# Layer norms applied by ScalarE with a scale and a bias per partition, in the projections and the feed-forward of a hybrid layer

### What does this kernel compute?

```python
def _layernorm(x, axis=-1, eps=1e-05):
    m = jnp.mean(x, axis=axis, keepdims=True)
    v = jnp.var(x, axis=axis, keepdims=True)
    return (x - m) / jnp.sqrt(v + eps)
...
    x = x + _L0_attn_a_ref(_layernorm(x, axis=-1), ...)   # gated linear recurrence
    x = x + _L0_ffn_ref(_layernorm(x, axis=-1), ...)      # token-shift feed-forward
    x = x + _L0_attn_b_ref(_layernorm(x, axis=-1), ...)   # attention with relative positions
    x = x + _L0_ffn_ref(_layernorm(x, axis=-1), ...)      # the same feed-forward
```

### What does the change do?

ScalarE applies the norm, VectorE makes the bias.

VectorE's four instructions `(x - mean) * rstd` go. In their place VectorE makes one small tile, `shift = -mean * rstd` (128 x 4), and ScalarE makes `x * rstd + shift`, four activations of 128 x 256 with scale and bias per partition. Where ScalarE does it in its order: in `project` the feed-forward's norm behind the xin copies, ln1's in front of the square root, ln3's at the end of the round; in `finish` behind the tanh of r, in front of the conversions of f_xk and f_xr.

```diff
--- before.py
+++ after.py
@@ -138,11 +138,12 @@
         self.mv = [m.sb(f"{tag}_mv{c}", [P, NT, 2]) for c in range(2)]
         self.ve = [m.sb(f"{tag}_ve{c}", [P, NT]) for c in range(2)]
         self.rstd = [m.sb(f"{tag}_rstd{c}", [P, NT]) for c in range(2)]
+        self.shift = [m.sb(f"{tag}_shift{c}", [P, NT]) for c in range(2)]
         self.gap = m.sb(f"{tag}_gap", [P, 1])
         self.xn = [m.sb(f"{tag}_xn{c}", [P, NT, D]) for c in range(2)]
 
-        self.stats_done, self.rstd_done, self.norm_done, self.tr_ready, self.tr_copied = m.sems(" ".join(
-            f"{tag}_{n}" for n in "stats_done rstd_done norm_done tr_ready tr_copied".split()))
+        self.stats_done, self.rstd_done, self.shift_done, self.norm_done, self.tr_ready, self.tr_copied = m.sems(" ".join(
+            f"{tag}_{n}" for n in "stats_done rstd_done shift_done norm_done tr_ready tr_copied".split()))
         if low:
             self.tr_low, = m.sems(f"{tag}_tr_low")
 
@@ -162,12 +163,18 @@
         pool.wait_ge(self.rstd_done, u * 2 + 1)
         pool.tensor_tensor(self.rstd[c][:], self.ve[c][:], minus_half[:], ALU.pow).then_inc(self.rstd_done, 1)
 
-    def dve_apply(self, dve, u, c, src):
+    def dve_shift(self, dve, u, c):
 
         dve.wait_ge(self.rstd_done, u * 2 + 2)
+        dve.scalar_tensor_tensor(self.shift[c][:], self.mv[c][:, :, 0], -1.0, self.rstd[c][:], ALU.mult, ALU.mult)\
+           .then_inc(self.shift_done, 1)
+
+    def act_apply(self, act, u, c, src):
+
+        act.wait_ge(self.shift_done, u + 1)
         for t in range(NT):
-            dve.tensor_scalar(self.xn[c][:, t, :], src[:, t, :], self.mv[c][:, t, 0:1],
-                              self.rstd[c][:, t:t + 1], ALU.subtract, ALU.mult).then_inc(self.norm_done, 1)
+            act.activation(self.xn[c][:, t, :], src[:, t, :], ACT.Identity, bias=self.shift[c][:, t:t + 1],
+                           scale=self.rstd[c][:, t:t + 1]).then_inc(self.norm_done, 1)
 
     def pe_transpose(self, pe, u, c, banks, ident, free):
 
@@ -521,6 +528,8 @@
                     for o in range(NF):
                         act.activation(xin[:, o, :], bank[2 + o][:], ACT.Identity, bias=v["b_in"][:, o:o + 1])\
                            .then_inc(xin_done, 1)
+                if on[1]:
+                    ffn.ln.act_apply(act, u - 1, 1 - c, xb[1 - c])
                 if on[2]:
                     ln3.act_copy(act, u - 2, c, bank[0:2], lt[:, 0])
                 if on[0]:
@@ -561,6 +570,8 @@
                     ffn.act_k(act, u - 1)
                     ffn.act_r(act, u - 1)
                     ffn.act_high(act, u - 1, 2)
+                if nxt >= 1:
+                    ln1.act_apply(act, u + 1, 1 - c, xl[1 - c])
                 if on[0]:
                     act.wait_ge(z_done, u + 1)
                     act.activation(zz[:], zz[:], ACT.Sqrt).then_inc(sq_done, 1)
@@ -577,7 +588,10 @@
                     act.wait_ge(f_ready, u - 1)
                     wait_pos(act, f_stored, (u - 2) * 64)
                     act.activation(fh[:], bank[0][0:32, :], ACT.Identity, bias=bfar[:]).then_inc(fh_done, 1)
-
+                if on[1]:
+                    ln3.act_apply(act, u - 1, 1 - c, xb[1 - c])
+
+            ln1.act_apply(act, 0, 0, xl[0])
             ln1.act_copy(act, 0, 0, bank[2:4], lnt[:, 0])
             rounds(act, body)
 
@@ -613,7 +627,7 @@
                     dve.wait_ge(xin_done, u * 2 * NF + 2 * NF)
                     dve.tensor_tensor(xin2[:, 1], xin[:], xin2[:, 0], ALU.subtract).then_inc(xin_lo, 1)
                 if on[1]:
-                    ffn.ln.dve_apply(dve, u - 1, 1 - c, xb[1 - c])
+                    ffn.ln.dve_shift(dve, u - 1, 1 - c)
                 if on[2]:
                     ln3.dve_low(dve, u - 2, bank[0:2], lt)
                 if on[0]:
@@ -633,7 +647,7 @@
                 if nxt >= 1:
                     dve.wait_ge(x_loaded[1 - c], (b + c) * 16 + 16)
                     ln1.dve_stats(dve, u + 1, 1 - c, xl[1 - c])
-                    ln1.dve_apply(dve, u + 1, 1 - c, xl[1 - c])
+                    ln1.dve_shift(dve, u + 1, 1 - c)
                 if on[0]:
                     dve.wait_ge(sq_done, u + 1)
                     dve.wait_ge(xg_done, u + 1)
@@ -668,7 +682,7 @@
                                 bv[:].rearrange("p (r h d) -> p r h d", r=NPR, h=HP), ALU.add)
                         ins.then_inc(vv_done, 1)
                 if on[1]:
-                    ln3.dve_apply(dve, u - 1, 1 - c, xb[1 - c])
+                    ln3.dve_shift(dve, u - 1, 1 - c)
                 if on[0]:
                     for h in range(2):
                         dve.wait_ge(y_ready, u * 2 + h + 1)
@@ -682,7 +696,7 @@
             dve.wait_ge(consts_set, 4)
             dve.wait_ge(x_loaded[0], 16)
             ln1.dve_stats(dve, 0, 0, xl[0])
-            ln1.dve_apply(dve, 0, 0, xl[0])
+            ln1.dve_shift(dve, 0, 0)
             ln1.dve_low(dve, 0, bank[2:4], lnt)
             rounds(dve, body)
 
@@ -1298,7 +1312,9 @@
             act.wait_ge(w_loaded, w_all)
             split_weights(act, None, w32, w, w_copied, w_split, None, act)
 
+            ffn.ln.act_apply(act, 0, 0, xb[0])
             ffn.act_input(act, 0, 0)
+            ffn.ln.act_apply(act, 1, 1, xb[1])
             ffn.act_high(act, 0, 0)
             ffn.act_high(act, 0, 1)
 
@@ -1309,6 +1325,8 @@
                 ffn.act_high(act, u, 2)
                 wait_pos(act, ffn.rv_done, u * 2)
                 ffn.act_r(act, u)
+                if nxt >= 2:
+                    ffn.ln.act_apply(act, u + 2, c, xb[(s + 2) % 4])
                 if nxt >= 1:
                     ffn.act_high(act, u + 1, 0)
                     ffn.act_high(act, u + 1, 1)
@@ -1333,10 +1351,10 @@
 
             x3_of(0, 0, 0, 0, 0)
             x3_of(1, 0, 1, 1, 0)
-            ffn.ln.dve_apply(dve, 0, 0, xb[0])
+            ffn.ln.dve_shift(dve, 0, 0)
 
             ffn.dve_mix(dve, 0, 0, 0)
-            ffn.ln.dve_apply(dve, 1, 1, xb[1])
+            ffn.ln.dve_shift(dve, 1, 1)
 
             def body(u, b, c, s, gen, nxt):
                 if nxt >= 2:
@@ -1344,7 +1362,7 @@
                 if nxt >= 1:
                     ffn.dve_mix(dve, u + 1, b + c, 1 - c)
                 if nxt >= 2:
-                    ffn.ln.dve_apply(dve, u + 2, c, xb[(s + 2) % 4])
+                    ffn.ln.dve_shift(dve, u + 2, c)
                 ffn.dve_out(dve, u, xb[s])
 
             rounds(dve, body)
```

### Where does the old version spend its time?

The page is one execution under the profiler, slowest core; times in us unless marked ns, Lnnn a source line. Parts: engine busy times, 40 slices in busy tenths (PEclk is TensorE's granted clock), DMA queues, the critical chain, the costliest instruction groups (busy, mean ns, idle before and its releaser), DMA issues. The chain is left out here.

```text
span 6620.6 us, 143729 instructions
## 1 busy us (share of the span) xinstructions
PE 5703.3 (86%) x58240; PEld 2965.5 (45%) x58240; DVE 4571.7 (69%) x5773; ACT 4049.9 (61%) x5618; POOL 4475.0 (68%) x4756
## 2 busy tenths in 40 slices
PE   5888888876999999999999999999999999997666
PEld 3444444442444444444444444444444444443444
DVE  6888888875666666666666666666666666666999
ACT  4555455544666666766666666666667666665333
POOL 3444444436777777877777777777777777774766
PEclk8988888887999999999999999999999999998778
DMA  1222222226767667667666766666766677663232
GB/s 54 74 63 78 78 69 69 78 82 188 209 212 212 206 209 211 208 208 213 211 206 211 211 206 211 210 212 206 213 208 210 207 212 210 208 209 111 89 96 73
DMA packets 835593, 1100.95 MB, mean 166 GB/s; under 512 B 69936, under 2 KB 780660, under 8 KB 834932
## 3 DMA queue, kind: packets, MB, share of 16 engines
q1 hardware_dynamic: 834932, 1091.77, 54.4%
HBM read 568.20 MB, written 523.23 MB: 165 GB/s over the span
## 5 line engine op out<-in xcount | busy, mean ns | idle before, releaser
L1052 DVE TENSOR_REDUCE at_mx_sb<-at_mx 128x2 f32<-128x1024 f32 x2048 | 2508.4, 1225 | 1539.8 <-PE at_mx L1123 1539.8
L981 ACT ACTIVATE at_p<-at_st 128x1024 f32<-128x1024 f32 x2048 | 2095.6, 1023 | 1120.2 <-PE at_st L1094 1120.2
L957 POOL TENSOR_TENSOR at_pos<-at_win,at_one 128x384 f16<-128x384 f32 x2048 | 1691.6, 826 | 865.6 <-DMA at_win<-scr_tab 863.6
L959 POOL TENSOR_TENSOR at_pos<-at_win,at_pos 128x384 f16<-128x384 f32 x2048 | 1870.9, 914 | 160.4
L1157 PE MATMUL at_o<-at_p,at_v 128*32 128x256 f32 x16384 | 1229.7, 389 | 0.1
L976 ACT ACTIVATE at_tab<-at_tab_bank 128x384 f32<-128x384 f32 x2048 | 1002.9, 490 | 345.7 <-PE at_tab_bank L1135 315.4
L1110 PE MATMUL at_mx<-at_k,at_q 55*128 55x128 f16 (+3 forms) x6912 | 882.1, 296 | 171.0 <-DVE at_mx_sb L1052 138.7
L1094 PE MATMUL at_st<-at_ident_h,at_pos 128*128 128x128 f16 x11264 | 965.1, 219 | 0.0
L1083 PE MATMUL at_st<-at_q,at_k 55*128 55x512 f16 (+3 forms) x6912 | 841.7, 295 | 0.0
L1135 PE MATMUL at_tab_bank<-at_wt,at_q 51*128 51x384 f16 x2048 | 675.0, 330 | 140.6 <-ACT at_tab L976 110.7
L1094 PEld LDWEIGHTS at_st<-at_ident_h,at_pos 128*128 128x128 f16 x11264 | 748.0, 98 | 21.7 <-issue 3.7
(11 more groups left out here) (180 smaller groups left out, 6422.4 us busy)
## 6 DMA issues: line engine op xcount, KB each, us to landing
scr_tab<-at_tab SPq DMA_DIRECT2D x1024, 384.0 KB, 3.5
at_win<-scr_tab SPq DMA_DIRECT2D x1024, 384.0 KB, 4.1
at_k<-scr_k SPq DMA_DIRECT2D x768, 64.0 KB, 2.9
scr_v<-pj_vp SPq DMA_DIRECT2D x32, 1024.0 KB, 5.3
at_v<-scr_v SPq DMA_DIRECT2D x128, 256.0 KB, 3.1
pj_xl<-in_x SPq DMA_DIRECT2D x32, 512.0 KB, 6.2
scr_x<-pj_xb SPq DMA_DIRECT2D x32, 512.0 KB, 3.0
at_q<-scr_q SPq DMA_DIRECT2D x256, 64.0 KB
```

The costliest lines, as they stand in the source:

```text
L957: pool.tensor_tensor(part[:, 0:TW], src[:], one[:].to_broadcast([P, TW]), ALU.mult).then_inc(tab_hi, 1)
L959: pool.tensor_tensor(part[:, LO:WW], src[:], part[:, 0:TW], ALU.subtract).then_inc(tab_lo, 1)
L981: act.activation(pt[s % PTS][:], st[s % 2][:], ACT.Exp).then_inc(exp_done, 1)
L1052: dve.tensor_reduce(mx[i // NT][:, kh, i % NT::NT], mx_bank[:].rearrange("p (hh c) -> p hh c", hh=HP), AX_X, ALU.max, negate=True).then_in ...
```

### How long did it take before?

| | |
|---|---|
| median of 3 runs | 6,623.69 us (6,620.48 to 6,625.03) |
| the profiled execution's own time | 6,622.72 us, span 6,620.6 us |
| busy share of the span: PE, DVE, ACT, POOL | 86%, 69%, 61%, 68% |
| `project`: one round (start of GpSimd's f_xk at 699.76 and at 744.18) | 44.42 us |
| of it busy, in 300 to 900 us: PE, DVE, ACT, POOL | 82%, 84%, 51%, 43% |
| `finish`: one round (start of f_xr on VectorE at 6244.34 and at 6261.40) | 17.06 us, with DVE busy throughout |
| in a round of `finish`: POOL f_xk remainder | 2.57 us (2.13 in `project`) |
| 12 k products of TensorE | 3.61 us |
| 8 transposes of TensorE, two copies of ScalarE after them | 1.09 us, 1.09 us |

### What did the forecast say?

VectorE was taken to bound the last stage, chains across engines the first. 6,624 us less 80 (last stage) and 66 (first stage) gave about 6,478 us, 8 times in 10 between 6,425 and 6,560.

### What happened to the run time?

New time over old: 1.0116, so slower.

The changed kernel takes 6,702.33 us (median of 4 runs, 6,694.32 to 6,706.55) against 6,623.64 us before: a ratio of 1.0116 with a 95% interval of 1.0101 to 1.0131. It is 79 us slower; 6,478 us were forecast.

The account below looks back on a forecast made before the run.

Parts of the forecast that it names:

- the wait for the root: First stage: ScalarE's square root follows ln1's apply and ends at 713.6, where the norm ended at 712.83; a loss of 0.9 us.
- 66 us forecast as gained there: First stage, 34 rounds of 44.4 us: a net gain of 2.0 us a round, 66 us in all.
- The apply was estimated at 1.4 us: ScalarE's four activations of 256 columns, estimated at 1.4 us from 1.06 us for 1,024 columns.
- a gain of 2.9 us: First stage: earlier feed-forward statistics (1.36) and its norm shrinking from 3.40 to 1.4; some 2.9 us remain after later xin copies.
- ScalarE's 2.7 us later copies: First stage: ScalarE's xin copies come behind ln3's apply, about 2.7 us later, set against the gains.
- the mechanism: Last stage: VectorE, never idle, loses its norms; ScalarE's in-order chain then sets the next f_diff, 2.6 us a round sooner.
- not 80: Last stage: 2.6 us a round over 31 rounds, a gain of 80 us.
- That the attention stage stays as it is: The attention stage, between the first and last stages, was to stay unchanged.
- The strongest case for a slower kernel: First stage: ScalarE's in-order waits all land, gains don't; 34 x 6.6 = 224 us lost against 80, 6,768 us; slower 0.07.

### Why was the prediction wrong?

The change makes the kernel 1.2% slower (1.0116, 1.0101 to 1.0131), where a gain of 146 us was forecast. The main cause is the place of one of the four moved norms: the apply of ln1 went in front of the square root in ScalarE's queue. VectorE's recurrence waits for that root. Between GpSimd's 1/sqrt and VectorE's use of the root there were 3.10 us of a round of 44.42 before, and now there are 6.59 of 47.71: the bias 2.08, the apply 2.07, a table load 1.28 and the root 1.06, one behind the other, with hand-offs. With the same instructions and only ln1's apply moved behind the root, the kernel took 6,547.35 us, 155 us less than the change and faster than before (0.9887, 0.9872 to 0.9902); with ln1's part of the change alone, 6,707.14 us. In that last run the collision of point 2 had not moved to its new place (the instruction hit there took 1.19 us as before), and still the first stage lost 92 us; with the other three norms moved and ln1's not, the first stage gained 19 us and the kernel took 6,576.08 us. Other runs shortened this stretch or another piece of the same chain and took part or all of the loss back (points 1 and 2); only the order takes it away with no instruction made shorter.

Against the forecast two misses in the first stage weigh about the same: the wait for the root came out 2.6 us a round dearer (point 1), and 2.7 us a round of a forecast gain did not come (point 2). Over 33 rounds they make the 174 us between 66 us forecast as gained there and 108 us measured as lost.

1. The square root's wait was seen, and forecast as a loss of 0.9 us a round (its own terms, 709.8 + 1.4 + 1.28 + 1.06 against 712.83, make 0.7); it measured 3.49. The step that failed is the sizing of the serial stretch. The bias was taken as free, since it is 128 x 4 elements, and alone it is (0.16 us). But it starts 0.06 us behind GpSimd's f_ka remainder (a subtraction of 128 x 1024 for the feed-forward), which GpSimd begins as soon as it has made the 1/sqrt, and it ends with that: 2.08 us. With GpSimd made to wait for the bias the kernel took 6,624.90 us, 77 less. The apply was estimated at 1.4 us for four activations by scaling 1,024 columns down; it takes 2.07, some 585 ns each of 256 columns. With the root's table loaded ahead of the apply the kernel took 6,639.81 us, 63 less.

   The Trainium skill states for one activation whose bias is a per-partition operand 280 ns + 0.833 ns per column, 93 ns more for a second such operand, and that neighbours overlap by 93 ns ("ScalarE: Activation LUTs", section "What ACT_TABLE_LOAD costs"). An estimate from these figures is 586 ns each, and 2.07 us for four. The trace agrees (585 ns and 2.07 us).

2. For the start of a round a gain of 2.9 us was forecast from the feed-forward's and ln3's norms leaving VectorE (the two gains that it names, 1.36 and 3.40 less 1.4, make 3.4; how much of ScalarE's 2.7 us later copies it took off, it doesn't work out); outside the root's stretch a round gained 0.2 us. The step that failed: 2.0 of the 3.40 us of f_xn, the feed-forward's norm, were taken as work that goes, but they were a wait for GpSimd's addition of b_out (2.34 us beside it; the same instruction on ln3's tile, with GpSimd idle, took 1.36 for four). When f_xn left, another instruction got the wait. ScalarE's copies of xin, the recurrence's input, now come behind ln3's apply, and that puts VectorE's subtraction for its low part, which had been done earlier, beside the addition: 3.38 instead of 1.19 us. With the addition held back it took 1.23 us and the kernel 6,609.74 us, 93 less, although the wait of point 1 was as long as ever (6.59 us). That the xin copies come later was seen and is true, but in this run they were late as well, so the delay did not by itself take the gain; what was not seen is the collision that it led to. The apply of f_xn, 2.07 us instead of 1.4 as in point 1, stands on this path too.

   The Trainium skill says that VectorE and GpSimd share one pair of ports under "an exclusive lock, not a bandwidth split", held for a whole instruction, and that a VectorE instruction with two inputs in SBUF needs it against a GpSimd instruction that reads SBUF ("SBUF — State Buffer", section "SBUF: two separate sides"). The trace agrees: the bias (2.08 us beside, 0.16 alone) and the xin subtraction (3.38 beside, 1.23 alone) are such instructions; the bias ends 0.02 us after GpSimd's, the subtraction 1.08 us after, about its own time.

3. In the last stage the mechanism was right: VectorE stops being the limit, and the chain through ScalarE's queue sets the round. The size was off: 16.07 us a round instead of 14.46, and the stage gained 26 us and not 80. From the start of f_xr (VectorE's mix for r) to ScalarE's conversion of f_xk (the mix for k) there are 5.37 us instead of 4.9 (the apply again), from the conversion to the next f_diff (the difference of neighbouring tokens, with which the mixes begin) 7.64 instead of 7.0, and f_diff to f_xr takes 3.06 instead of 2.56, since f_diff itself takes 1.69 us instead of 1.19. In the middle piece TensorE runs the k products slowly, 4.84 us instead of 3.61: it has stood idle for 2.63 us ahead of them, and in their stretch (6302.0 to 6306.3) the granted clock was 0.52, close to the lower of its two levels (1.2 and 2.4 GHz). Before, it was 0.75 in the same products, which followed without a wait on 1.89 us of other products, these behind 6.15 us of idleness. One product's min/median/max in ns, before and after, from the views of the tile f_xk:

```profile
L106 PE MATMUL fi_bank<-f_xk,fi_ffn_wk x276: 379/379/634, 6112.5 to 6491.0; 128*128 128x512 f16 x138
```
```profile
L106 PE MATMUL fi_bank<-f_xk,fi_ffn_wk x300: 379/634/634, 6205.9 to 6593.8; 128*128 128x512 f16 x150
```

4. That the attention stage stays as it is was right (4,477.8 and 4,476.0 us). The strongest case for a slower kernel was named by its mechanism, waits in ScalarE's order, but priced at 6,768 us as a sum of waits all landing at once; what landed was one of them, and two collisions with GpSimd that it did not have.

What stays open: three runs that shortened the first stage brought more than the instructions they shortened: 77 us for some 61 with GpSimd waiting for the bias, 63 for 41 with the root's table loaded early, 93 for 69 with the addition of b_out held back. TensorE's mean granted clock between 100 and 1400 us was 0.92, 0.93 and 0.94 in these three, against 0.89 after the change, but it had been 0.89 before it too. With the addition held back TensorE's products with Wq fell from 523 to 380 ns (one round's of them had a granted clock of 0.57 after the change and of 1.00 there). This goes with the surplus, but no run held it apart.

### What carries over to other kernels?

When work moves to an engine that runs in order, price what stands behind it in that queue and who waits for that: here the apply was welcome on ScalarE behind the square root (6,547 us) and a loss in front of it (6,702 us). Before an instruction's time is counted as a gain, look what the other engines do at that moment; if its duration holds a wait (3.40 us where 1.36 would do), the wait can pass to another instruction. And a tiny instruction on a path is not free where it can be blocked for the length of a large one.

### What did the runs show of the hardware?

A VectorE instruction on 128 x 4 elements took 0.15 us alone and 2.08 us when a GpSimd subtraction of 128 x 1024 had started 0.06 us ahead of it. Four ScalarE activations of 256 columns with scale and bias per partition took 2.07 us, where one of 1,024 columns without them took 1.06. One such activation took 585 ns, about as long as 512 columns copied from PSUM without them (604); with a bias per partition 512 columns took 675 (the xin copy), so a part of the 585 goes with the operands and not with the size. ScalarE's table load of 1.28 us followed the apply at once and was followed by the root 0.02 us later, so in ScalarE's queue it took its own length and no more.
